# Attention-and-experts kernel: ScalarE's and TensorE's order inside a period is changed, and four of nine periods become a hardware loop

## Chip, cores and metric

One core of one Trainium2 chip. The metric is the device time in microseconds of one launch, median of three runs.

## What is computed

Two layers with a residual each, on `x` of 4 x 1024 rows of 512 numbers, float32:

```python
x = x + layernorm(attn(layernorm(x)))        # RWKV attention
x = x + layernorm(ffn(layernorm(x)))         # shared FFN + 64 routed experts, 6 per row

# attn: shifted is x moved by one row in time
xk, xv, xr = (x * m + shifted * (1 - m) for m in (mix_k, mix_v, mix_r))
k, v, r = xk @ Wk.T, xv @ Wv.T, xr @ Wr.T
out = (sigmoid(r) * rwkv(k, v)) @ Wo.T
# rwkv: per channel a running maximum, and two running sums num and den with decay exp(w)
```

The change touches the attention layer alone.

## The kernel before

The 4096 rows are cut into NT = 8 tiles of 512 (two tiles to one sequence of 1024, so even tiles start with an empty state and odd ones take it from `carry`). Channels lie in CK = 4 chunks of 128 partitions. Every engine has its own program, written by hand, and they meet through counting semaphores. The attention layer runs in periods, `period(tau, par)` for tau = 0 to 8. In period tau each engine works on up to four tiles at once:

- VectorE (DVE) does the scans of tile tau, chunk by chunk: `gaps` (L1329: the running maximum, then `k - max` at L1345), `scans` (L1349: products with `v` at L1356 and L1359, two sums by scan, denominator at L1361, and the product with `sr` at L1372), `refine` (L1374, ends with `rw` at L1386). Between these it makes the mixed inputs of tile tau+1 (`mix`, L1320, into a ring of six slots), and for tile tau+2 the differences `diff` (L1315, L1317) and the first mixes. Near the end it does `gaps(tau+1, ., 0)` and the moments of the third layernorm, `ln3(tau-1)`.
- TensorE (PE) does the output product of tile tau-1 (`output`, L544), the projections K, V and R of tile tau+1 (`project`, L537; KJ, VJ, RJ with a chunk number 0 to 3), the 16 transposes of tile tau+2 (`transposes`, L527, chunks 0 to 2 first, chunk 3 later), and KJ 0 to 2 of tile tau+2. PSUM has two banks: `even` for K, V and the transposes, `odd` for R and the output. So `transposes` of a chunk waits until ScalarE has read the V chunk out of `even` (`v_ready`, L532), KJ of tile tau+2 waits for all four `xnT_read` (L600), `output` waits until all four `r_read` have read `odd` (`r_ready`, L575), and RJ 0 waits until `y_scaled` has read it (`y_ready`, L590).
- ScalarE (ACT) does `recip` (L819), the exponentials `exps` (L808: three Relu, two Exp, five instructions at L811 to L817), `ln1_normalise(tau+2)` (L776), and reads PSUM: `k_read` (L789), `v_read` (L796), `xnT_read` (L782: the transposed tile, which `diff` needs), `r_read` (L802, a Sigmoid, which needs another function table), `y_squares` and `y_scaled` (L826, L839). `exp_table` (L857) loads the table of the exponentials again.
- GpSimd (POOL) works out the layernorm scales and adds the residual by DMA; SyncE (SP) loads `x` and stores `h` and `x1`.

`exps(tau, c)` waits for `gap_ready`, which is DVE's L1345; `scans(tau, c)` waits for `exps(tau, c)`; `v_read(tau+1, c)` overwrites `v_sb` and so waits for `r_times_v`, DVE's L1359 in `scans(tau, c)`. Each engine takes its instructions strictly in the order written, so an instruction that waits holds all behind it. Before the change `periods` (L262) is a Python loop, and all nine periods are written out with constants.

After the attention come the shared FFN, the routing, the experts and the last layernorm (from L614 on for PE).

Of the kernel before, what the change touches and what calls it, by code (L numbers as in the profile page):

```python
# [15 lines left out]
CK = C // P  # L16
# [4 lines left out]
NT = N // TT  # L21
# [19 lines left out]
KJ, VJ, RJ = range(3)  # L41
# [5 lines left out]
def sandwich(nc, t):  # L47

    ctx = ExitStack()
    with ctx:  # L50
# [210 lines left out]

        def periods(eng, period):  # L262

            for tau in range(NT + 1):
                period(tau, tau % 2)

        def experts_until(step):
# [26 lines left out]
        def has(tau, ahead):  # L294

            return not isinstance(tau, int) or 0 <= tau + ahead < NT
# [187 lines left out]
        def _(pe):  # L484
# [52 lines left out]
            def project(bank, tau, j, ck):  # L537

                pe.wait_ge(S["mixed"], 12 * tau + 4 * j + ck + 1)
                for d in range(CK):  # L540
                    mm = pe.matmul(bank[:, d, :], W(j)[:, ck, d * P:(d + 1) * P], mix_slot(4 * j + ck), start=(ck == 0), stop=(ck == CK - 1))  # L541
                mm.then_inc(S["mix_used"], 1)
# [28 lines left out]
            def period(tau, par):  # L571
                ahead, behind = has(tau, 1), has(tau, -1)
                if behind:
                    if has(tau, 0):
                        pe.wait_ge(S["r_ready"], 4 * (tau + 1))  # L575
                    else:
                        pe.wait_ge(S["y_ready"], 4 * (tau - 1))
                    for ck in range(2):
                        output(odd, tau - 1, ck)
                if ahead:  # L580
                    project(even, tau + 1, KJ, CK - 1)
                if behind:
                    for ck in range(2, CK):
                        output(odd, tau - 1, ck)
                if ahead:
                    pe.wait_ge(S["k_ready"], 4 * (tau + 2))
                    for ck in range(CK):
                        project(even, tau + 1, VJ, ck)
                    if behind:
                        pe.wait_ge(S["y_ready"], 4 * tau)  # L590
                    else:
                        pe.wait_ge(S["r_ready"], 4)
                    project(odd, tau + 1, RJ, 0)
                    if has(tau, 2):
                        transposes(even, tau + 2, *range(CK - 1))
                    for ck in range(1, CK):
                        project(odd, tau + 1, RJ, ck)
                if has(tau, 2):
                    transposes(even, tau + 2, CK - 1)
                    pe.wait_ge(S["xnT_ready"], 4 * (tau + 3))  # L600
                    for ck in range(CK - 1):
                        project(even, tau + 2, KJ, ck)
                if last(tau):

                    pe.wait_ge(S["h_loaded"], 16)
                    pe.wait_ge(S["v_ready"], CK * NT)
                    for c in range(CK):
                        h_transpose(even[:, c, :], c)
                    pe.wait_ge(S["gate_loaded"], 16)
                    logits(turn_bank, 0)  # L610
# [162 lines left out]
        def _(act):  # L773
# [86 lines left out]
            def ffn_round(q):  # L860

                act.wait_ge(S[f"raw_loaded{q}"], 16)
                act.activation(su_hi[:, q * 2048:(q + 1) * 2048], raw[q], ACT.Copy).then_inc(S["ffn_hi"], 1)
# [67 lines left out]
            def period(tau, par):  # L931
# [21 lines left out]
                if here:  # L953
                    recip(tau, 1)
                    if first(tau):
                        ffn_round(0)
                        ffn_round(1)
                    if has(tau, 2):
                        ln1_normalise(tau + 2)
                    exps(tau, 2)  # L960
                    if behind and ahead:
                        y_scaled(odd, tau - 1)
                    if last(tau):
                        y_squares(odd, tau - 1)
                        for c in range(CK):
                            h_copy(even[:, c, :], 0, c)
                    recip(tau, 2)
                    if last(tau):
                        y_scaled(odd, tau - 1)
                    if ahead:  # L970
                        for c in range(CK - 1):
                            v_read(even, tau + 1, c)
                    if has(tau, 2):
                        xnT_read(even, tau + 2, *range(CK - 1))
                    exps(tau, 3)
                    if last(tau):
                        scores(turn_bank, 0)
                        exp_table()
                    if ahead:
                        v_read(even, tau + 1, CK - 1)  # L980
                    if has(tau, 2):
                        xnT_read(even, tau + 2, CK - 1)
                    recip(tau, 3)
                if ahead:
                    for c in range(CK):
                        r_read(odd, tau + 1, c)
                    exp_table()
                    exps(tau + 1, 0)

            periods(act, period)  # L990

# [813 lines left out]
```

## Time and profile before

| what | us |
|---|---|
| median of three runs | 1248.77 |
| the three runs | 1243.22, 1253.48, 1248.77 |
| the profiled execution | 1243.22 |
| its span, first to last instruction | 1241.5 |
| PE busy in the span | 1137.4 |
| DVE busy | 873.0 |
| ACT busy | 681.3 |

1.7 us of the profiled execution lie outside its span. The attention layer takes the first 510 us, periods 2 to 5 are 57.70 us each and look alike. A time before a row is its start, counted from the span's start. A product of 512 columns in float32 shows as two records in the trace, so a projection of one chunk (4 products) is 8 records. PE's records overlap a little; what matters is from start to start.

### The profile page before, as it was taken

How to read it: one execution, taken by the hardware profiler on the slowest of the kernel's cores; microseconds unless marked ns; L12 is line 12 of the kernel's file. 1: busy time of each engine (PE TensorE's matmuls, PEld its weight loads, DVE VectorE, ACT ScalarE, POOL GpSimd, SP SyncE). 2: the span in 40 equal slices, each digit the busy share in tenths (PEclk: the TensorE clock that was granted, in tenths of full speed). 3: DMA queues.
4: the chain of work that ended last, by engine and by line, in shares of the span. 5: the costliest groups of instructions: out<-in, count | busy, mean ns of one | idle time of the engine just before them, and what ended most of it. 6: DMA issues, size and time to landing. Idle time of an engine off the chain costs nothing.

```text
span 1241.5 us, 15557 instructions
## 1 busy us (share of the span) xinstructions
PE 1137.4 (92%) x5080; PEld 782.9 (63%) x5080; DVE 873.0 (70%) x2093; ACT 681.3 (55%) x1121; POOL 296.6 (24%) x268
## 2 busy tenths in 40 slices
PE   5998999999999995979999889999998999899884
PEld 3434444444444443668888778888887887788761
DVE  4599999999999988769988944444444444444375
ACT  2466667666767766832323245565565556555343
POOL 2010202021120111200000024433443343444246
PEclk9999999999999996979999999999999999999997
DMA  8401132222222223766453058989988988987799
GB/s 323 170 4 35 16 120 34 102 34 102 41 96 34 102 60 113 169 211 233 148 189 131 5 179 242 258 238 265 252 227 259 244 234 240 256 238 187 178 312 363
DMA packets 79536, 206.22 MB, mean 166 GB/s; under 512 B 10208, under 2 KB 10336, under 8 KB 76640
## 3 DMA queue, kind: packets, MB, share of 16 engines
q1 hardware_dynamic: 59424, 156.98, 36.4%
q0 software_dynamic: 20032, 48.24, 20.5%
q8 instruction: 41, 0.67, 0.2%
q14 instruction: 39, 0.32, 0.1%
HBM read 145.93 MB, written 59.28 MB: 165 GB/s over the span
## 4 chain that ended last, share of the span: by engine, by line
PE 57%; DMA 20%; DVE 12%; issue 5%; ACT 4%; POOL 1%; POOLq 0%; SPq 0%; DVEq 0%; ACTq 0%
PE bank L541 24%; DMA ysh<-k_sb,mixf 15%; PE bank L548 8%; PE bank L678 4%; DMA xres<-h,mixf 3%; PE bank L653 2%; PE bank L654 2%; PE bank L655 2%; PE bank L635 2%; PE bank L637 2%; PE bank L636 2%; PE bank L498 2%; DMA xnd<-ysh 2%; PE bank L667 1%; DVE hb L1532 1%
## 5 line engine op out<-in xcount | busy, mean ns | idle before, releaser
L541 PE MATMUL bank<-mix_ring,weights 128*128 128x512 f32 x768 | 334.8, 593 | 6.8 <-ACT xnT L786 4.5
L541 PEld LDWEIGHTS bank<-mix_ring,weights 128*128 128x128 f32 x768 | 144.7, 190 | 185.8 <-issue 175.7
L1229 POOL DMA_INDIRECT ysh<-k_sb,mixf x64 | 111.8, 1746 | 233.7 <-DMA ysh<-k_sb,mixf 92.0
L548 PE MATMUL bank<-weights,rw 128*128 128x512 f32 x256 | 115.4, 606 | 2.2 <-ACT sr L806 2.2
L998 ACT ACTIVATE k_sb<-bank 128x512 f32<-128x512 f32 x64 | 38.2, 598 | 141.9 <-PE bank L637 141.9
L1667 DVE TENSOR_TENSOR run_max<-run_max 128x256 f32<-128x256 f32 x64 | 27.2, 426 | 112.3 <-ACT e_split L1034 109.6
L635 PE MATMUL bank<-h_high,ffn_w 128*128 128x512 f32 x256 | 102.1, 399 | 2.8 <-ACT k_sb L998 2.8
L653 PE MATMUL bank<-ffn_w,s_split 128*128 128x512 f32 x256 | 102.3, 399 | 0.1
L654 PE MATMUL bank<-ffn_w,s_split 128*128 128x512 f32 x256 | 101.1, 395 | 0.0
L655 PE MATMUL bank<-ffn_w,s_split 128*128 128x512 f32 x256 | 100.6, 393 | 0.0
L1203 POOL DMA_INDIRECT xres<-h,mixf x48 | 53.3, 1111 | 197.9 <-DVE mixf L1653 184.2
L636 PE MATMUL bank<-h_low,ffn_w 128*128 128x512 f32 x256 | 100.0, 391 | 0.0
L637 PE MATMUL bank<-h_high,ffn_w 128*128 128x512 f32 x256 | 99.9, 390 | 0.0
L1673 DVE TENSOR_TENSOR wkv_split<-wkv,xnd_split 128x1024 fp32r<-128x1024 f32 x48 | 58.8, 1225 | 52.2 <-ACT xnd_split L1042 52.1
L678 PE MATMUL bank<-xnT,wkv 128*128 128x128 f32 x768 | 94.6, 277 | 0.1
L1139 POOL TENSOR_SCALAR rstd<-mv 128x4 f32<-128x4 f32 x16 | 9.6, 600 | 343.9 <-DVE mv L1294 337.4
L548 PEld LDWEIGHTS bank<-weights,rw 128*128 128x128 f32 x256 | 49.7, 195 | 65.2 <-issue 62.2
L678 PEld LDWEIGHTS bank<-xnT,wkv 128*128 128x128 f32 x768 | 90.4, 193 | 0.3 <-issue 0.3
L1643 DVE TENSOR_TENSOR k_sb<-k_sb 128x512 f32<-128x512 f32 x64 | 44.1, 689 | 61.5 <-ACT k_sb L998 61.5
L1326 DVE SCALAR_TENSOR_TENSOR mix_ring<-xnd,vecs,xnT 128x512 f32<-128x512 f32 x96 | 70.1, 745 | 2.7 <-PE bank L541 1.8
L1050 ACT ACTIVATE k_sb<-bank,mixf 128x512 f32<-128x512 f32 x64 | 44.1, 689 | 48.6 <-PE bank L695 46.9
L693 PE MATMUL bank<-xnd_split,e_split 128*128 128x512 f32 x128 | 56.3, 440 | 10.6 <-ACT e_split L1034 6.8
(227 smaller groups left out, 2301.4 us busy)
## 6 DMA issues: line engine op xcount, KB each, us to landing
wkv<-in_w SPq DMA_DIRECT2D x96, 512.0 KB
state<-in_w SPq DMA_DIRECT2D x32, 512.0 KB
xin<-h SPq DMA_DIRECT2D x8, 1024.0 KB, 6.4
xin<-in_x SPq DMA_DIRECT2D x7, 1024.0 KB, 5.2
xres<-in_x POOLq DMA_DIRECT2D x7, 1024.0 KB, 9.1
h<-hb SPq DMA_DIRECT2D x7, 1024.0 KB, 4.3
x<-xres SPq DMA_DIRECT2D x7, 1024.0 KB, 6.6
ht<-xnT SPq DMA_DIRECT2D x7, 1024.0 KB, 8.3
```

Source lines behind the costliest of these rows:

```text
L541: mm = pe.matmul(bank[:, d, :], W(j)[:, ck, d * P:(d + 1) * P], mix_slot(4 * j + ck), start=(ck == 0), stop=(ck == CK - 1))
L548: mm = pe.matmul(bank[:, s, :], rw[:, ck, s * P:(s + 1) * P], W(3)[:, ck, :], start=(ck == 0), stop=(ck == CK - 1))
L635: pe.matmul(up_bank, hi, hT_hi[:, ck, :], start=(ck == 0), stop=False)
L636: pe.matmul(up_bank, hi, hT_lo[:, ck, :], start=False, stop=False)
L637: mm = pe.matmul(up_bank, lo, hT_hi[:, ck, :], start=False, stop=(ck == CK - 1))
L653: pe.matmul(y_bank[:, s, :], hi, w_hi, start=(j == 0), stop=False)
L654: pe.matmul(y_bank[:, s, :], hi, w_lo, start=False, stop=False)
L655: mm = pe.matmul(y_bank[:, s, :], lo, w_hi, start=False, stop=(j == SJ - 1 and k < NT - 1))
L678: mm = pe.matmul(e_up_bank[:, i * CAP:(i + 1) * CAP], w1_sb[e % WB][:, ck, i * P:(i + 1) * P], xdT[q][:, ck, :], start=(ck == 0), stop=(ck ...
L1229: pool.indirect_dma_start(t["ysh"], bass.IndirectOffsetOnAxis(ap=scatter_token[:, q:q + 1], axis=0), e_out[q], None, compute_op=ALU.add).t ...
L1326: dve.scalar_tensor_tensor(out=mix_slot(n), in0=xnd[:, ck, :], scalar=vecs[:, MK + j, ck:ck + 1], in1=xnT[:, ck, 0:TT], op0=ALU.mult, op1= ...
L1673: dve.tensor_tensor(w2_lo[e % WB], w2_sb[e % WB].rearrange("p k c -> p (k c)"), w2_hi.bitcast(F32), ALU.subtract).then_inc(S["w2_lo_ready" ...
```

## The change

`periods` writes out periods 0, 1 and 6, 7, 8, and makes periods 2 to 5 a hardware loop of two rounds with two periods each. In the loop tau is a register: each value that a wait compares with, and each DMA address, is worked out by register instructions. PE does RJ 0 and RJ 1 ahead of transposes 0 to 2, where it did RJ 0 alone. ACT does `exps(tau, 2)` ahead of `ln1_normalise(tau+2)`, `exps(tau, 3)` ahead of the first three `xnT_read`, and `exps(tau+1, 0)` ahead of the four `r_read` and the reload of the table. DVE's, POOL's and SP's orders are as they were.

```diff
--- before.py
+++ after.py
@@ -261,7 +261,12 @@
 
         def periods(eng, period):
 
-            for tau in range(NT + 1):
+            for tau in range(2):
+                period(tau, tau)
+            with eng.Fori(0, (NT - 4) // 2) as i:
+                for par in range(2):
+                    period(2 * i + 2 + par, par)
+            for tau in range(NT - 2, NT + 1):
                 period(tau, tau % 2)
 
         def experts_until(step):
@@ -590,10 +595,11 @@
                         pe.wait_ge(S["y_ready"], 4 * tau)
                     else:
                         pe.wait_ge(S["r_ready"], 4)
-                    project(odd, tau + 1, RJ, 0)
+                    for ck in range(2):
+                        project(odd, tau + 1, RJ, ck)
                     if has(tau, 2):
                         transposes(even, tau + 2, *range(CK - 1))
-                    for ck in range(1, CK):
+                    for ck in range(2, CK):
                         project(odd, tau + 1, RJ, ck)
                 if has(tau, 2):
                     transposes(even, tau + 2, CK - 1)
@@ -955,9 +961,9 @@
                     if first(tau):
                         ffn_round(0)
                         ffn_round(1)
+                    exps(tau, 2)
                     if has(tau, 2):
                         ln1_normalise(tau + 2)
-                    exps(tau, 2)
                     if behind and ahead:
                         y_scaled(odd, tau - 1)
                     if last(tau):
@@ -970,22 +976,22 @@
                     if ahead:
                         for c in range(CK - 1):
                             v_read(even, tau + 1, c)
-                    if has(tau, 2):
-                        xnT_read(even, tau + 2, *range(CK - 1))
                     exps(tau, 3)
                     if last(tau):
                         scores(turn_bank, 0)
                         exp_table()
+                    if has(tau, 2):
+                        xnT_read(even, tau + 2, *range(CK - 1))
                     if ahead:
                         v_read(even, tau + 1, CK - 1)
                     if has(tau, 2):
                         xnT_read(even, tau + 2, CK - 1)
                     recip(tau, 3)
                 if ahead:
+                    exps(tau + 1, 0)
                     for c in range(CK):
                         r_read(odd, tau + 1, c)
                     exp_table()
-                    exps(tau + 1, 0)
 
             periods(act, period)
```

Lines from L267 on are five higher in the changed kernel on PE, and up to six on ACT and DVE.

ACT, period 1, from `v_read` of chunks 0 to 2 on. L800 is `v_read`, L786 `xnT_read`, L811 to L817 are `exps(1, 3)`, L822 and L824 `recip`. Before:

```order
L800 ACTIVATE v_sb<-bank 128x512 [waits r_times_v,mix_used] x3
L786 ACTIVATE xnT<-bank 128x512 [waits turned,shift_ready]
L786 ACTIVATE xnT<-bank 128x512 [waits turned] x2
L811 ACTIVATE wkv<-wkv,vecs 128x512 [waits gap_ready]
L812 ACTIVATE wkv<-wkv,vecs 128x512
L813 ACTIVATE wkv<-wkv,vecs 128x512
L815 ACTIVATE wkv<-wkv 128x1024 [waits lifted]
L817 ACTIVATE wkv<-wkv,ceiling 128x512 [waits lifted]
L800 ACTIVATE v_sb<-bank 128x512 [waits r_times_v,mix_used]
L786 ACTIVATE xnT<-bank 128x512 [waits turned,shift_ready]
```

The same place in the changed kernel:

```order
L806 ACTIVATE v_sb<-bank 128x512 [waits r_times_v,mix_used] x3
L817 ACTIVATE wkv<-wkv,vecs 128x512 [waits gap_ready]
L818 ACTIVATE wkv<-wkv,vecs 128x512
L819 ACTIVATE wkv<-wkv,vecs 128x512
L821 ACTIVATE wkv<-wkv 128x1024 [waits lifted]
L823 ACTIVATE wkv<-wkv,ceiling 128x512 [waits lifted]
L792 ACTIVATE xnT<-bank 128x512 [waits turned,shift_ready]
L792 ACTIVATE xnT<-bank 128x512 [waits turned] x2
L806 ACTIVATE v_sb<-bank 128x512 [waits r_times_v,mix_used]
L792 ACTIVATE xnT<-bank 128x512 [waits turned,shift_ready]
```

The five instructions of `exps` have moved ahead of three `xnT_read`.

ACT, end of period 1, from the Sigmoid's table load on; sr is what `r_read` writes. Before:

```order
L806 ACT_TABLE_LOAD [waits ns_ready]
L806 ACTIVATE sr<-bank 128x512 [waits mix_used]
L806 ACTIVATE sr<-bank 128x512 [waits ns_ready,mix_used] x3
L858 ACT_TABLE_LOAD
L811 ACTIVATE wkv<-wkv,vecs 128x512 [waits gap_ready]
L812 ACTIVATE wkv<-wkv,vecs 128x512
L813 ACTIVATE wkv<-wkv,vecs 128x512
L815 ACTIVATE wkv<-wkv 128x1024 [waits lifted]
L817 ACTIVATE wkv<-wkv,ceiling 128x512 [waits lifted]
```

The same place in the changed kernel:

```order
L817 ACTIVATE wkv<-wkv,vecs 128x512 [waits gap_ready]
L818 ACTIVATE wkv<-wkv,vecs 128x512
L819 ACTIVATE wkv<-wkv,vecs 128x512
L821 ACTIVATE wkv<-wkv 128x1024 [waits lifted]
L823 ACTIVATE wkv<-wkv,ceiling 128x512 [waits lifted]
L812 ACT_TABLE_LOAD [waits ns_ready]
L812 ACTIVATE sr<-bank 128x512 [waits mix_used]
L812 ACTIVATE sr<-bank 128x512 [waits ns_ready,mix_used] x3
L864 ACT_TABLE_LOAD
```

`exps(2, 0)`, and its wait for DVE, now stands ahead of the reads that free the bank for `output`.

PE, periods 0 and 1, from the K projection of tile 1 on; L534 are the transposes, L541 projections, 4 to a chunk, L548 the output. Before:

```order
L541 MATMUL bank<-mix_ring,weights 128x512 x44
L534 MATMUL bank<-ident,xin 128x128 x12
L541 MATMUL bank<-mix_ring,weights 128x512 x12
L534 MATMUL bank<-ident,xin 128x128 x4
L541 MATMUL bank<-mix_ring,weights 128x512 x12
L548 MATMUL bank<-weights,rw 128x512 x8
```

The same place in the changed kernel:

```order
L546 MATMUL bank<-mix_ring,weights 128x512 x48
L539 MATMUL bank<-ident,xin 128x128 x12
L546 MATMUL bank<-mix_ring,weights 128x512 x8
L539 MATMUL bank<-ident,xin 128x128 x4
L546 MATMUL bank<-mix_ring,weights 128x512 x12
L553 MATMUL bank<-weights,rw 128x512 x8
```

One projection of a chunk has moved from behind the first twelve transposes to ahead of them.

## Rows read from the trace of the kernel before

**Rows 1.** Windows, one whole period: busy us of each engine (xinstructions), PEclk, DMA, GB/s
```profile
165.46:223.16 57.70, 56.95 (x146) 26.01 (x145) 54.63 (x98) 39.75 (x66) 10.01 (x11) 1.00 0.27 73
```

**Rows 2.** Timeline, PE, periods 1 and 2: start, us, line, instructions, [idle before <-releaser]
```profile
177.21 7.03 PE L548 MATMUL bank<-weights,rw 128*128 128x512 f32 x16
...
194.38 17.33 PE L541 MATMUL bank<-mix_ring,weights 128*128 128x512 f32 x40
...
211.54 1.47 PE L534 MATMUL bank<-ident,xin 128*128 128x128 f32 x12
...
212.85 10.47 PE L541 MATMUL bank<-mix_ring,weights 128*128 128x512 f32 x24
...
223.16 0.60 PE L534 MATMUL bank<-ident,xin 128*128 128x128 f32 x4
...
224.50 10.57 PE L541 MATMUL bank<-mix_ring,weights 128*128 128x512 f32 x24 [0.75 <-ACT xnT L786]
```

**Rows 3.** Timeline, ACT, same period, columns as in rows 2
```profile
198.14 2.91 ACT L779 ACTIVATE xin<-xin,offset,rstd 128x512 f32<-128x512 f32 x4
...
200.97 0.70 ACT L811 ACTIVATE wkv<-wkv,vecs 128x512 f32<-128x512 f32 x1
...
204.36 2.38 ACT L847 ACTIVATE xres<-bank,rstd 128x512 f32<-128x512 f32 x4
...
212.24 1.57 ACT L786 ACTIVATE xnT<-bank 128x512 f32<-128x512 f32 x3 [1.84 <-PE bank L534]
...
220.21 0.60 ACT L800 ACTIVATE v_sb<-bank 128x512 f32<-128x512 f32 x1 [3.02 <-DVE wkv L1359]
...
225.65 1.28 ACT L806 ACT_TABLE_LOAD   x1
...
226.94 2.06 ACT L806 ACTIVATE sr<-bank 128x512 f32<-128x512 f32 x4
```

**Rows 4.** Timeline, DVE, from the end of period 1 to that of period 2
```profile
155.18 0.69 DVE L1317 TENSOR_TENSOR xnd<-xnT 128x512 f32<-128x512 f32 x1 [0.33 <-ACT xnT L786]
...
176.22 0.69 DVE L1356 TENSOR_TENSOR wkv<-wkv,v_sb 128x512 f32<-128x512 f32 x1 [0.79 <-ACT wkv L817]
...
199.45 0.69 DVE L1345 TENSOR_TENSOR wkv<-k_sb,run_max 128x512 f32<-128x512 f32 x1
...
211.73 0.69 DVE L1345 TENSOR_TENSOR wkv<-k_sb,run_max 128x512 f32<-128x512 f32 x1
...
212.87 0.69 DVE L1317 TENSOR_TENSOR xnd<-xnT 128x512 f32<-128x512 f32 x1 [0.39 <-ACT xnT L786]
...
219.45 0.67 DVE L1359 TENSOR_TENSOR wkv<-wkv,v_sb 128x512 f32<-128x512 f32 x1
...
226.32 0.69 DVE L1345 TENSOR_TENSOR wkv<-k_sb,run_max 128x512 f32<-128x512 f32 x1
```

**Rows 5.** Timeline, period 0: PE twice, then DVE
```profile
96.08 1.54 PE L534 MATMUL bank<-ident,xin 128*128 128x128 f32 x12 [3.07 <-ACT v_sb L800]
...
119.51 7.03 PE L548 MATMUL bank<-weights,rw 128*128 128x512 f32 x16
...
98.92 0.68 DVE L1317 TENSOR_TENSOR xnd<-xnT 128x512 f32<-128x512 f32 x1
```

**Rows 6.** Timeline, end of period 6: DVE, DVE, DVE, then PE
```profile
451.69 0.69 DVE L1345 TENSOR_TENSOR wkv<-k_sb,run_max 128x512 f32<-128x512 f32 x1
...
456.57 0.69 DVE L1386 SCALAR_TENSOR_TENSOR rw<-wkv 128x512 f32<-128x512 f32 x1
...
459.80 0.69 DVE L1356 TENSOR_TENSOR wkv<-wkv,v_sb 128x512 f32<-128x512 f32 x1 [2.54 <-ACT wkv L817]
...
454.95 15.70 PE L548 MATMUL bank<-weights,rw 128*128 128x512 f32 x32 [2.15 <-ACT sr L806]
```

**Rows 7.** Timeline, ACT, start of the program
```profile
8.65 0.21 ACT L916 ACTIVATE vecs<-vecs 128x4 f32<-128x4 f32 x1 [6.58 <-DMA vecs<-in_vecs]
```

**Rows 8.** Waits of DVE, 60 to 480 us: us in total, times, longest
```profile
DVE wkv L1356 <- issue: 0.2, 1, 0.2
```

## The prediction

> **What bounds the kernel now.** I read the page first (DVE and ACT idle most of the FFN, PE 92% busy overall), then the windows of one attention period, then the timelines of PE, ACT and DVE over that period, the two odd ends (period 0 and periods 6 and 7), and last DVE's waits. The windows show PE busy for 56.95 of 57.70 us and DVE for 54.63 [rows 1]; periods 3, 4 and 5 read the same. PE's one gap in a period is 0.75 us, the copy of the last transposed chunk [rows 2]. So PE sets the pace. But DVE is no idle engine: its waits in the period are 0.79 and 0.39 us [rows 4], the remainder of its 3 us is spread as gaps of a few hundredths between dependent instructions and can't be used. DVE is some 1.2 us of waiting away from being the bound. ACT is busy 39.75 and has room, but it takes its instructions in order, so what counts there is who waits behind which instruction.
>
> **The anchor.** I call d the start of DVE's first `diff(tau+2, 0)` in a period, and give all times of the changed kernel from d. In the trace d is 212.87 (and 155.18 a period earlier) [rows 4]. From d DVE's work runs on without regard to PE, if nothing holds it:
> - end of r_times_v of chunk 3: 219.45 + 0.67 - 212.87 = 7.25
> - `gap_ready` of the next tile's chunk 0: 226.32 + 0.69 - 212.87 = 14.14
> - start of the next `scans(., 0)`: 176.22 - 155.18, less the 0.79 of waiting = 20.25
> - `gap_ready` of chunk 2: 199.45 + 0.69 - 155.18 - 0.79 = 44.17
> - `gap_ready` of chunk 3: 211.73 + 0.69 - 155.18 - 0.79 = 56.45 [all rows 4]
>
> From ACT: `exps` takes 204.36 - 200.97 = 3.39, `ln1_normalise` 200.97 - 198.14 = 2.83, `y_scaled` 2.38, a chunk copy 0.60, a table load 1.28, `r_read` 2.06 [rows 3].
>
> **Moving xnT_read behind exps(tau, 3), and RJ 1 ahead of the transposes.** These push the copy of the first transposed chunk later. Before, the transposes start at 211.54, the copy at 212.24, DVE's `diff` at 212.87: 1.33 from transposes to d. DVE had finished `gaps` of chunk 3 at 212.42 and waited 0.39 for it [rows 2 to 4]. Now (a) the copy stands behind `exps(tau, 3)`, which can't start before that `gap_ready`: d is at the earliest 56.45 + 0.05 + 3.39 + 0.63 = 60.5 after the last d. And (b) the transposes start a chunk (3.43) later on PE. DVE's own order has `diff` ahead of `refine(tau, 2)` and `scans(tau, 3)`, so these are held too. By (a) alone DVE's period becomes 60.5 instead of 57.7.
>
> What PE then waits for. Transposes of chunk 3 need `v_read` of chunk 3, which needs r_times_v: 7.25 + 0.09 + 0.60 + 0.05 = 8.0 after d. PE is there at -1.33 + 1.31 + 6.86 = 6.84 (two chunks, not three, now lie between the two groups of transposes), so it waits 1.15; before, it had 2.3 to spare (v_read done at 220.81, transposes at 223.16). That slack is what hid this chain.
>
> **exps(tau+1, 0) ahead of r_read.** PE goes on with the copy and KJ 0 to 2: 8.0 + 1.34 + 10.41 = 19.75 (224.50 - 223.16, and 177.21 + 57.70 - 224.50 [rows 2]), and wants to start `output`. `r_read` now ends at 14.14 + 0.07 + 3.39 + 1.28 + 2.06 + 0.06 = 21.0: a wait of 1.25. Before, it ended at 229.0, 5.9 ahead of PE. The gain is DVE's 0.79 of waiting for `exps`: that is already left out above.
>
> **exps(tau, 2) ahead of ln1_normalise.** ACT was free at 198.14 and filled the time until `gap_ready` (200.14) with 2.83 of `ln1_normalise` [rows 3, 4]. Now it idles until then, and `y_scaled` ends at 44.17 + 0.06 + 3.39 + 2.83 + 2.38 + 0.03 = 52.9. PE is through the V projection at 21.0 + 17.17 + 13.73 = 51.9 and waits 1.0 with RJ 0. Before, `y_scaled` ended at 206.74 and RJ 0 began at 208.1. Then two chunks, 6.86: transposes at 59.76, and d again at 59.76 + 1.33 = 61.1, later than the 60.5 of (a). The period is 61.1: 3.4 more than 57.7, as the three waits add up (1.15 + 1.25 + 1.0). No one of them is hidden by the other two, since each is behind DVE's clock.
>
> **Period 0.** PE had waited 3.07 for `v_read` ahead of the transposes [rows 5]; RJ 1 now fills that. But `xnT_read` behind `exps(0, 3)` puts d at 98.92 + 0.04 + 3.39 + 0.63 = 103.0 instead of 98.92 (DVE came there straight from `gaps`), and `output` at 103.0 + 21.0 = 124.0 instead of 119.51 [rows 5]. Then d of period 1: no wait for `y_scaled` yet, RJ 0 at 124.0 + 30.9 = 154.9, transposes 161.8, d 163.1. Four periods more of 61.1: 407.5, and `output` in period 6 at 428.5. Before it stands at 119.51 + 5 x 57.70 = 408.0. PE is 20.5 late.
>
> **Periods 6 and 7: something comes back.** There `r_read` waited for PE, and behind it stood the table load and `exps(7, 0)`; DVE waited 2.54 for it and began `scans(7, 0)` at 459.80 [rows 6]. Now `exps(7, 0)` starts at `gap_ready`, 452.38, and is over at 455.8; DVE is free at 457.26 (end of L1386): 2.5 gained. From there the chain of waits runs through DVE and ACT, not PE. PE's `output(6)` comes over 4 us later than it would, but its reader, `y_squares`, stands behind two more chunks of `exps` and has the room. Net 20.5 - 2.5 = 18.0.
>
> **The loop.** It has 258 instructions on DVE, 71 of them register work, for two periods; PE has 46 such and ACT 48. The trace of before shows no register instruction. The nearest row is a DVE instruction behind a handful of semaphore steps, 0.22 us late [rows 8]; the lower bound is nothing, as most stand behind an instruction of 0.6 to 1.3 us that is still running. No gain: no row shows an engine waiting for code before. The jumps (into the loop, back once, out) are not shown either; between 0 and the 6.58 that a tiny load takes from start to use [rows 7], three times on DVE, the engine whose time now counts. PE runs ahead of its products there and ACT has slack. I take 1 for the registers and 2 for the jumps, near the low end, since DVE's rows show only hundredths between instructions: 3, with 0 and 20 as ends.
>
> The jump is where a rule of the Trainium skill speaks against this change: "Runtime: NRT & Kernel Launch", Instruction fetch mechanics, has code fetched strictly ahead, and a taken branch to code outside of the small window held has to wait for a fetch. By "Advanced Engine Details and Errata", Control Flow Timing, the branch itself is 51 to 108 ns, and the sum would be 18.3 by that alone. No row here shows either.
>
> **The sum.** 1243.2 (profiled) + 18.0 + 3 = 1264.2. The profiled execution is the lowest of the three runs shown and 5.6 under their median; from the median it is 1269.8. I say 1268. A measurement of this kernel can tell about 1% (12.5 us) from no change.
>
> **The rivals.**
> - A, DVE absorbs it. If all of DVE's 57.70 - 54.63 = 3.07 were usable, its stall of 3.6 would cost 0.5 in a period; the tail gives 2.5 back, and it ends at about 1245 to 1251. For: the busy count. Against: DVE's waits by cause are about a third of that, the rest comes with dependent instructions and is there again.
> - B, not slower. `xnT_read` gets through in time (the transposes are the releaser of DVE's 0.39, not ACT's order), PE's 2.3 of slack covers the rest, and what is left is the 3.07 filled in period 0 and the 2.5 of the tail: 1243.2 - 5.6 = 1237.6 against the profiled run, 1243 by the median. It decides only if DVE's order had other work ahead of `diff`; it has none.
> - C, the loop dominates. Each jump holds DVE for about the 6.58 of rows 7 and the registers show: 18.0 + 20 on 1248.8, about 1287; with half of it 1277.
> - PE's clock: behind a gap of 2.15 us 32 records took 15.70, where twice 7.03 is 14.06 [rows 2, 6]: 1.6 more. The new gaps are about 1 us each, and the whole is bounded by a few of these, 0 to 5; it is inside the range.
>
> **How the numbers follow.** Forecast (three waits in a period, small loop) 0.68, A 0.14, B 0.05, C 0.13. The range 1251 to 1284 leaves out B, half of A and the far end of C. Slower by over 1%: forecast and C, 0.80; within 1%: A and most of B, 0.16; faster 0.04.
>
> **What would show it.** In the changed trace, periods of 61 us instead of 57.7; DVE waiting 3.5 to 4.5 us at L1323 (`diff`) for ACT, where it waited 0.39; PE waiting about 1 us each at L539 for `v_read`, L553 for `sr`, and L546 for `xres`; in period 7 no wait of DVE for the first `exps`. If DVE's wait at `diff` is under 1 us, (a) is wrong. If periods 2 to 5 are much longer than period 1's equivalent, it is the loop. If a period is still 57.7, the forecast is wrong altogether.

## The result, and the profile after

The changed kernel takes 1278.7 us (median, 1278.13 to 1292.84) where the kernel before takes 1249.9 (1243.22 to 1253.48): a ratio of 1.0236, 95% interval 1.0207 to 1.0267. It is 2.4% slower, 28.8 us. The 1292.84 is an execution in a slower state, and the ratio leaves it out. The forecast was slower, 1268 us in a range of 1251 to 1284: the sign holds and so does the mechanism of the moves. The size is 10.7 us short: 7.8 of it because the change costs 28.8 us and not 21, the rest because 1268 counts from about 1247 us for the kernel before.

The profiled execution of the changed kernel took 1276.52 us, 1274.6 of it the span. Where the attention layer ends is seen at PE's first product of the routing's logits (L498 before, L503 after), whose row is the best single place to compare all kernels below. PE's timeline of the kernel before, a row not shown yet (columns: start, us, engine, line, operation and tiles, records, idle before and its releaser):

```profile
487.32 7.06 PE L498 MATMUL bank<-gate_w,xnT 128*128 128x64 f32 x32 [14.92 <-ACT xnT L893]
```

And PE's timeline of the changed kernel, with the same row last:

```profile
113.93 12.29 PE L546 MATMUL bank<-mix_ring,weights 128*128 128x512 f32 x24 [0.75 <-ACT xnT L792]
126.06 7.03 PE L553 MATMUL bank<-weights,rw 128*128 128x512 f32 x16
...
280.66 7.13 PE L546 MATMUL bank<-mix_ring,weights 128*128 128x512 f32 x16 [1.12 <-ACT xres L853]
...
297.07 0.65 PE L539 MATMUL bank<-ident,xin 128*128 128x128 f32 x4 [1.10 <-ACT v_sb L806]
298.55 10.56 PE L546 MATMUL bank<-mix_ring,weights 128*128 128x512 f32 x24 [0.82 <-ACT xnT L792]
310.28 7.13 PE L553 MATMUL bank<-weights,rw 128*128 128x512 f32 x16 [1.17 <-ACT sr L812]
...
345.38 8.82 PE L546 MATMUL bank<-mix_ring,weights 128*128 128x512 f32 x16 [3.94 <-ACT xres L853]
...
439.32 7.03 PE L553 MATMUL bank<-weights,rw 128*128 128x512 f32 x16
...
490.67 16.79 PE L553 MATMUL bank<-weights,rw 128*128 128x512 f32 x32 [6.56 <-ACT sr L812]
...
516.02 7.06 PE L503 MATMUL bank<-gate_w,xnT 128*128 128x64 f32 x32 [6.81 <-ACT xnT L899]
```

The reader is to see four things. The logits start at 516.02 instead of 487.32, 28.7 us late: the attention layer alone accounts for as much as the medians differ by. (The two spans differ by 33.1; the other 4.4 lie behind this row, where no instruction was changed, and this stretch came out between 754 and 764 us over all profiled executions here, with that of the kernel before at the low end.) The three new waits are there, each about 1 us, at the lines that were forecast: `xres` 1.12, `v_sb` 1.10, `sr` 1.17 in period 3. Not every period has all three: the wait for `sr` is there in two of the five periods, those in which PE's 24 records ahead of it took 10.56 us and not 12.26. One wait stands out, 3.94 us at 345.38, and the 16 records behind it took 8.82 us instead of 7.13. And in period 0, 24 records took 12.29 us, where those of period 3 take 10.56.

Windows of the changed kernel, three periods, each from the start of `output` to the next (columns as in [rows 1]); they answer to [rows 1]:

```profile
126.06:186.71 60.65, 58.84 (x145) 26.52 (x144) 52.08 (x87) 36.80 (x63) 8.59 (x11) 0.97 0.16 35
248.47:310.28 61.81, 57.59 (x146) 25.65 (x144) 52.04 (x86) 39.71 (x67) 8.14 (x11) 1.00 0.24 69
310.28:376.95 66.67, 59.38 (x144) 26.34 (x145) 57.19 (x102) 40.10 (x67) 9.95 (x11) 0.97 0.23 63
```

A period was 57.70 us; now one written out is 60.65, one in the loop 61.81, and the one behind the loop's jump back 66.67. The other two are 61.76 and 62.37.

DVE's timeline of the changed kernel, end of period 3 and start of period 4; it answers to [rows 4]:

```profile
283.36 0.69 DVE L1351 TENSOR_TENSOR wkv<-k_sb,run_max 128x512 f32<-128x512 f32 x1
288.90 0.69 DVE L1323 TENSOR_TENSOR xnd<-xnT 128x512 f32<-128x512 f32 x1 [4.84 <-ACT xnT L792]
...
291.77 0.69 DVE L1392 SCALAR_TENSOR_TENSOR rw<-wkv 128x512 f32<-128x512 f32 x1
...
306.41 0.38 DVE L1300 BATCH_NORM_AGGREGATE mv<-stats 128x2 f32<-128x6 f32 x4 [0.15 <-DVE stats L1296]
309.67 0.69 DVE L1385 TENSOR_TENSOR wkv<-wkv 128x512 f32<-128x512 f32 x1 [2.88 <-issue]
```

DVE stands 4.84 us at `diff` for the transposed chunk, where it stood at most 0.39 before. Some 8 us of its own work stand right behind: `refine(tau, 2)`, whose data are there already, and `scans(tau, 3)`, whose exponentials ACT has ready at 287.6, 1.3 us before DVE goes on. At 309.67 it stands 2.88 us for nothing that another engine does ("issue"): this is the place where the loop jumps back, and it is the only such wait.

DVE's waits of the changed kernel, 60 to 520 us (us in total, times, longest):

```profile
DVE xnd L1323 <- ACT xnT L792: 30.4, 6, 6.4
DVE wkv L1362 <- ACT wkv L823: 5.5, 5, 1.6
DVE wkv L1385 <- issue: 2.9, 1, 2.9
...
DVE rw L1392 <- DVE wkv L1387: 1.6, 8, 0.2
```

The first row is the change's price: 30.4 us at `diff`, against three waits of up to 0.4 before. The last is register work of the loop between two dependent instructions, eight times 0.2 us: the same row is there in loop_alone, and in no kernel that is written out.

### The profile page after: what moved, and what is told of

The parts are those of the page before. It is cut to its first block, busy times and chain, and to the rows that moved or that the text cites. A ratio compares the mean times of both kernels' runs of the same rounds, so it can differ in the third digit from the quotient of the medians.

```text
span 1274.6 us, 15912 instructions
## 1 busy us (share of the span) xinstructions
PE 1153.8 (91%) x5080; PEld 786.3 (62%) x5080; DVE 873.7 (69%) x2093; ACT 682.8 (54%) x1121; POOL 293.0 (23%) x268
## 4 chain that ended last, share of the span: by engine, by line
PE 26%; DMA 20%; DVE 8%; issue 4%; ACT 3%; POOL 1%; POOLq 0%; SPq 0%; DVEq 0%; ACTq 0%
DMA ysh<-k_sb,mixf 15%; PE bank L684 4%; PE bank L659 2%; PE bank L661 2%; PE bank L660 2%; DMA xres<-h,mixf 2%; PE bank L641 2%; PE bank L643 2%; PE bank L642 2%; PE bank L503 2%; DMA xnd<-ysh 2%; PE bank L553 1%; PE bank L699 1%; PE bank L673 1%; PE bank L700 1%
## 5 line engine op out<-in xcount | busy, mean ns | idle before, releaser
L546 PE MATMUL bank<-mix_ring,weights 128*128 128x512 f32 x768 | 346.9, 609 | 13.9 <-ACT xres L853 6.9
L546 PEld LDWEIGHTS bank<-mix_ring,weights 128*128 128x128 f32 x768 | 148.4, 195 | 201.4 <-issue 194.5
L659 PE MATMUL bank<-ffn_w,s_split 128*128 128x512 f32 x256 | 103.0, 402 | 5.5 <-DVE s_split L1652 5.5
```

Source lines behind the costliest of these rows:

```text
L659: pe.matmul(y_bank[:, s, :], hi, w_hi, start=(j == 0), stop=False)
```

## The experiments

Twelve kernels, each timed against the kernel before, whose median was 1247.97 to 1249.19 in these rounds. Times are medians; "logits" is the start of the row at L498 or its counterpart, 487.32 in the kernel before and 516.02 in the changed one.

| kernel | time | ratio, 95% interval | logits |
|---|---|---|---|
| loop_alone | 1252.61 | 1.0040, 1.0012 to 1.0069 | 488.29 |
| moves_alone | 1271.66 | 1.0182, 1.0153 to 1.0211 | 507.35 |
| xnT_alone | 1267.89 | 1.0145, 1.0105 to 1.0185 | 506.97 |
| rj_alone | 1258.68 | 1.0089, 1.0058 to 1.0120 | 498.06 |
| rr_alone | 1247.34 | 0.9977, 0.9946 to 1.0008 | 487.86 |
| e2_alone | 1251.91 | 1.0006, 0.9975 to 1.0036 | 492.72 |
| moves_but_xnT | 1264.15 | 1.0102, 1.0072 to 1.0133 | 503.00 |
| moves_dve | 1247.74 | 0.9982, 0.9950 to 1.0014 | 488.41 |
| moves_loop_once | 1266.63 | 1.0154, 1.0124 to 1.0184 | 507.84 |
| all5_dve | 1259.80 | 1.0102, 1.0059 to 1.0144 | 494.78 |
| tail_alone | 1247.64 | 0.9993, 0.9971 to 1.0015 | 484.65 |
| no_bubble | 1247.59 | 0.9991, 0.9965 to 1.0016 | 486.73 |

### The change cut in two: loop_alone and moves_alone

loop_alone has the new `periods` and nothing else; moves_alone has the four moves of PE and ACT and the old Python loop.

```diff
 # loop_alone
-            for tau in range(NT + 1):
+            for tau in range(2):
+                period(tau, tau)
+            with eng.Fori(0, (NT - 4) // 2) as i:
+                for par in range(2):
+                    period(2 * i + 2 + par, par)
+            for tau in range(NT - 2, NT + 1):
                 period(tau, tau % 2)
```

> The kernel before with periods 2 to 5 as a hardware loop and nothing moved. The result's trace shows DVE waiting 2.88 us for nothing named at the loop's jump back, and DVE has about 1.2 us of waiting to give in a period. Theory (a small cost, the jump and a few register instructions): +3 to +5 us. Rival (the loop is what made the result some 11 us worse than the 18 forecast for the moves): +9 to +13. Rival (code fetched at each of three jumps): +15 or more. If the loop costs nothing: within 1.

> All four moves, all nine periods written out. Theory: +18 us by the forecast's sum, and up to +22 with PE's half-clock stretches, which the changed kernel shows in four of its periods. Rival (the moves are absorbed by DVE): +2. Rival (the loop is half of the result): +14 or less. Periods 2 to 5 should be 61.1 us each from output to output.

The moves take 20.0 us in the trace, the loop 1.0. The rival by which the loop dominates is gone. (In time loop_alone is 5.0 us slower, with 1.5 to 8.6 as its interval. Only 1.0 of it lies ahead of the logits in its trace, and where the rest lies isn't shown: the stretch behind them, 762.9 us, is as long as in kernels without a loop.) But 20.0 and 1.0 make 21, and the whole change takes 28.7: on top of the moves the loop costs 8.7. That rest needed an explanation of its own, and the last runs are for it.

Without the loop `output` starts at 125.25 and, five periods on, at 430.57: 61.06 a period, where 61.1 was forecast.

### One move alone: xnT_alone, rj_alone, rr_alone, e2_alone

```diff
 # xnT_alone, ACT
-                    if has(tau, 2):
-                        xnT_read(even, tau + 2, *range(CK - 1))
                     exps(tau, 3)
...
+                    if has(tau, 2):
+                        xnT_read(even, tau + 2, *range(CK - 1))
 # rj_alone, PE
-                    project(odd, tau + 1, RJ, 0)
+                    for ck in range(2):
+                        project(odd, tau + 1, RJ, ck)
...
-                    for ck in range(1, CK):
+                    for ck in range(2, CK):
 # rr_alone, ACT
+                    exps(tau + 1, 0)
                     for c in range(CK):
                         r_read(odd, tau + 1, c)
                     exp_table()
-                    exps(tau + 1, 0)
 # e2_alone, ACT
+                    exps(tau, 2)
                     if has(tau, 2):
                         ln1_normalise(tau + 2)
-                    exps(tau, 2)
```

> Only xnT_read of chunks 0 to 2 behind exps(tau, 3). Theory: DVE's own work plus the wait for exps and the copy makes a period of 60.5 us, with no new wait of PE for sr or xres, only for v_read (T3 then follows DVE): 5 x 2.8 + 3.2 = +17 us. Rival (it needs the transposes to be later as well, so this move alone is covered by PE's 2.3 us of slack): 0 to +3.

> Only RJ 1 ahead of the transposes. Theory: diff(tau+2, 0) is 3.4 us later, PE waits 1.15 us for v_read of chunk 3 in each of periods 1 to 5, period 0 gains about 0.8: +5 us, periods of 58.9. Rival (DVE's waiting of 1.2 us covers it): 0 to -3, with the 3.07 us of period 0 filled.

> Only exps(tau+1, 0) ahead of the four r_read. Theory: alone this costs nothing in periods 0 to 5 (r_read ends 21.0 us after DVE's first diff, PE wants the bank at 22.0) and gives 2.5 us back at the start of period 7, so -2.5 us; periods stay at 57.7. Rival (r_read is late by itself): PE waits at output in each period, +3 to +7.

> Only exps(tau, 2) ahead of ln1_normalise. Theory: y_scaled ends about 2.0 us later, PE wants it 1.4 us after its old end, so PE waits 0.7 us with RJ 0 in periods 2 to 5: +3 us. Rival (slack covers it): 0.

xnT_alone starts the logits 19.65 us late and so has nearly the whole price of the four moves by itself; its waits of DVE (60 to 480 us) begin with:

```profile
DVE xnd L1317 <- ACT xnT L786: 24.1, 6, 4.1
```

Its `output` starts at 123.08 and 427.65, 60.91 a period on average (59.24, 61.89, 60.91, 59.13 and 63.40). DVE's first `diff` of a period, the d of the forecast, comes 60.3 us after the last one on average, close to the 60.5 of step (a); the rest is where PE's clock fell in the last period.

rj_alone cost 10.7 us at the logits, twice what was expected, and PE's timeline (periods 1 and 2) shows why:

```profile
167.77 0.63 PE L534 MATMUL bank<-ident,xin 128*128 128x128 f32 x4 [1.06 <-ACT v_sb L801]
169.15 10.57 PE L541 MATMUL bank<-mix_ring,weights 128*128 128x512 f32 x24 [0.75 <-ACT xnT L787]
...
226.72 0.63 PE L534 MATMUL bank<-ident,xin 128*128 128x128 f32 x4 [1.06 <-ACT v_sb L801]
228.10 12.26 PE L541 MATMUL bank<-mix_ring,weights 128*128 128x512 f32 x24 [0.75 <-ACT xnT L787]
```

Behind the same wait of 1.06 us the same 24 records took 10.57 us in one period and 12.26 in the next. The windows of these two stretches, and of 2 us inside the second (PEclk is the third value from the end):

```profile
228.10:240.20 12.10, 12.10 (x25) 5.25 (x26) 11.75 (x24) 9.82 (x14) 2.84 (x4) 0.86 0.26 87
169.15:179.55 10.40, 10.40 (x24) 4.66 (x25) 9.99 (x22) 9.23 (x13) 1.88 (x3) 1.00 0.32 102
229.00:231.00 2.00, 2.00 (x3) 0.73 (x3) 1.93 (x6) 1.97 (x3) 0.00 (x0) 0.50 0.94 316
```

The granted clock is 1.00 (2.4 GHz) where the records took 10.57, and 0.86 where they took 12.26, since part of that stretch is at the lower level: 0.50 from 229 to 231 us (1.2 GHz). The periods of rj_alone are 58.95, 60.65, 58.94, 60.65, 58.95: 1.25 each for the wait, and 1.7 more in two of five for the clock. So the length of the wait alone doesn't tell which it will be. In period 0, behind a wait of 2.36, it was 12.26 too.

rr_alone gives back at the tail what was forecast (its logits follow its last regular `output` 2.6 us sooner), and loses 3.2 in period 0, ahead of anything that the move touches. Its PE timeline there:

```profile
96.34 2.79 PE L534 MATMUL bank<-ident,xin 128*128 128x128 f32 x12 [3.08 <-ACT v_sb L800]
98.93 12.16 PE L541 MATMUL bank<-mix_ring,weights 128*128 128x512 f32 x24
```

The transposes behind the same wait took 1.54 us in the kernel before [rows 5] and 2.79 here, and the 24 records behind them 12.16 instead of 10.47: PE's clock fell in this execution and not in that one. (The transposes took 2.79 in xnT_alone too.) In this trace the two ends cancel, and in time no difference can be told: 0.9977. In the written-out periods the move costs nothing when it stands alone (57.70).

e2_alone makes each period about 1 us longer, and 5.4 in all; its row of PE's waits, five of up to 1.1, is the wait for `y_scaled`:

```profile
PE bank L541 <- ACT xres L847: 3.9, 5, 1.1
```

Its time reads 1.0006: 5 us in a trace aren't confirmed by a median whose interval is 4 us to each side.

The four alone add up to 36 us (19.65, 10.7, 0.5, 5.4), together they take 20.0. They are not a sum.

### All but the worst one, and VectorE's order mended: moves_but_xnT, moves_dve

moves_but_xnT is moves_alone without the edit of xnT_alone. moves_dve is moves_alone with one more, on DVE:

```diff
 # moves_dve
                     gaps(tau, par, 3)
+                    refine(tau, 2)
+                    scans(tau, par, 3)
                     if has(tau, 2):
                         diff(tau + 2, 0)
                         mix(tau + 2, KJ, 0)
-                    refine(tau, 2)
-                    if has(tau, 2):
                         diff(tau + 2, 1)
                         mix(tau + 2, KJ, 1)
-                    scans(tau, par, 3)
```

> All moves but xnT_read, written out. Theory: PE still waits for v_read of chunk 3 (1.15 us), and for y_scaled now and then; exps(tau, 3) starts behind the copies. +5 to +10 us against +18 with it. Rival (xnT_read's place costs nothing, the later transposes do it all): the same as with all four moves, +18.

> All four moves, written out, and DVE does refine(tau, 2) and scans(tau, 3) ahead of diff and mix of tau+2, chunks 0 and 1. Theory (DVE's order in front of the late copy is what costs): DVE waits some 1.5 us for exps(tau, 3) instead of 4 for the copy, v_read is no longer late, and most comes back: +2 to +6 us. Rival (the cost lies in ACT's order as such, through sr and xres): +12 to +18, PE's waits for sr and xres as they are.

With `xnT_read` back in its place a period is still 61.10 (`output` at 120.70 and 426.20); only period 0 comes back (120.70 against 125.25). The logits are 15.7 us late, and neither the +5 to +10 nor the +18 had that. PE's timeline of moves_but_xnT, periods 2 and 3, has the three waits that the forecast added up:

```profile
229.07 0.63 PE L534 MATMUL bank<-ident,xin 128*128 128x128 f32 x4 [1.06 <-ACT v_sb L801]
230.44 10.57 PE L541 MATMUL bank<-mix_ring,weights 128*128 128x512 f32 x24 [0.75 <-ACT xnT L787]
242.11 7.13 PE L548 MATMUL bank<-weights,rw 128*128 128x512 f32 x16 [1.10 <-ACT sr L807]
...
274.30 7.13 PE L541 MATMUL bank<-mix_ring,weights 128*128 128x512 f32 x16 [1.03 <-ACT xres L848]
```

So there are two separate ways to 61 us: ACT's (`xnT_read` late, 60.91 alone) and PE's (transposes late, three waits, 61.10). Undoing one leaves the other. Both end at the same place: DVE's wait at `diff`, 24.1 us in all in xnT_alone and 24.8 here.

moves_dve undoes neither and brings nearly everything back: its logits start 1.1 us late instead of 20.0. Its window over one period, to hold against [rows 1]:

```profile
180.11:237.81 57.70, 56.95 (x146) 26.00 (x145) 54.48 (x96) 39.71 (x67) 10.75 (x11) 1.00 0.27 73
```

57.70 again (57.69 to 57.76 in the first three periods, 58.26 and 57.95 in the last two), and DVE has no wait at `diff` at all. The same instructions, the same order on PE and ACT: 18.9 of the 20.0 us were that DVE stood at an instruction whose data come late, with its own work behind it. That is the cause, shown by a run. Not all is free: `output` of period 1 starts at 122.35 instead of 119.51, as PE now waits 3.39 us in period 0 for DVE's K mix, and the tail gives 2.6 back. DVE's new order without the four moves was not run.

### Why the loop costs 8.7 and not 1: moves_loop_once, all5_dve

moves_loop_once has all moves and the loop in a single round (`Fori(0, 1)`, periods 4 and 5 written out), so no engine jumps back. all5_dve is the whole change with DVE's order of moves_dve.

> All four moves, and a loop of a single round: periods 2 and 3 are its body, 4 and 5 are written out behind it, so no engine jumps back. If what the loop adds on top of the moves (8.7 us in moves_alone against the change: logits start 507.35 against 516.02) is the jump back and the clock that falls behind it, this run is within 1 to 3 us of moves_alone: ratio 1.018 to 1.021, logits start 507.5 to 510. Rival, the register work between dependent instructions: half of it stays (two looped periods of four), logits start 511 to 512, ratio 1.021 to 1.023.

> The whole change, loop included, with VectorE's queue mended: refine of tile tau+2 and the scans of chunk 3 stand ahead of diff and mixes of chunks 0 and 1 of tile tau+2. If VectorE's missing slack is why the loop costs 8.7 us on top of the moves and only 1.0 alone, the loop is covered here as it was in the kernel before: ratio 0.998 to 1.005, logits start 488.5 to 491. Rival, the loop costs 8 us on top of the moves whatever VectorE's order is: logits start 497, ratio 1.005 to 1.008.

Without the jump back the logits start at 507.84, 0.5 behind moves_alone, and 1.0154 and 1.0182 are the same by their intervals. But this run took away more than the jump. Its waits of DVE, 60 to 520 us:

```profile
DVE xnd L1323 <- ACT xnT L792: 28.8, 6, 5.7
DVE wkv L1362 <- ACT wkv L823: 7.1, 6, 1.6
DVE wkv L1385 <- ACT wkv L830: 1.5, 1, 1.5
DVE mv L1300 <- DVE stats L1296: 1.1, 5, 0.5
```

The changed kernel's row of eight waits of 0.2 at L1392 is missing, and PE waits 0.75 for `xnT` in every period, where looped periods have 0.82. With a single round tau has only one value in each of the two periods, and by the trace no register work is left in them. So the run can't tell the jump from the register work; what it shows is that a loop with neither costs 0.5 at most.

The rows of the two kernels let the 8.2 us between their logits be estimated, though. From a d to the end of the next `gaps` of chunk 3, where DVE begins to wait for `diff`, DVE takes 56.2 to 56.6 us in moves_loop_once, and in the changed kernel 56.8, 57.4, 60.0 and 57.4. Less the 2.88 of the jump that is 0.5 to 0.9 more in each looped period, 2.7 in sum: register work, on the engine that has no slack left. The jump itself is 2.9, the fallen clock behind PE's wait of 3.94 is 1.7, the clock in period 5 is 0.6, and 0.25 lies ahead of the loop. A run with the register work and without the jump was not made.

My explanation by then was that the loop is cheap alone because DVE has slack there. all5_dve gives DVE its slack back, and by that should have started its logits before 491. It started at 494.78, 6.4 behind moves_dve; the rival's figure (497) was nearer, and the ratio, 1.0102, lies above both ranges. The explanation missed something, and the traces of loop_alone and all5_dve side by side show it. DVE's timeline of loop_alone, at the jump:

```profile
291.35 0.69 DVE L1384 TENSOR_TENSOR wkv<-wkv 128x512 f32<-128x512 f32 x1 [2.87 <-issue]
```

PE's timeline of loop_alone, ahead of RJ 0 of the same period:

```profile
324.24 3.70 PE L546 MATMUL bank<-mix_ring,weights 128*128 128x512 f32 x8 [0.42 <-ACT xres L852]
```

DVE's timeline of all5_dve, at the jump:

```profile
295.94 0.69 DVE L1385 TENSOR_TENSOR wkv<-wkv 128x512 f32<-128x512 f32 x1 [2.78 <-issue]
```

ACT's timeline of all5_dve, `exps(tau, 2)`, `ln1_normalise` and `y_scaled` of the same period:

```profile
322.90 0.72 ACT L817 ACTIVATE wkv<-wkv,vecs 128x512 f32<-128x512 f32 x1 [4.29 <-DVE wkv L1351]
...
326.31 2.92 ACT L785 ACTIVATE xin<-xin,offset,rstd 128x512 f32<-128x512 f32 x4
329.13 2.39 ACT L853 ACTIVATE xres<-bank,rstd 128x512 f32<-128x512 f32 x4
```

PE's timeline of all5_dve, ahead of RJ 0:

```profile
331.65 8.82 PE L546 MATMUL bank<-mix_ring,weights 128*128 128x512 f32 x16 [3.37 <-ACT xres L853]
```

The jump holds DVE as long in both, and both have the register work. In both, PE's RJ 0 waits for `y_scaled`, which stands behind `exps(tau, 2)` and so behind DVE. In loop_alone that wait is 0.42, in all5_dve 3.37: 2.95 more, and `ln1_normalise`, which the change put between the two, takes 2.92. So it is the move of e2_alone that uses up PE's slack for `y_scaled` and lets DVE's stall through to PE; and behind a wait that long PE's clock falls (8.82 us for 16 records instead of 7.13, 1.7 more). 3.37 and 1.7 are 5.1 of the 6.4; a wait of 0.82 for `y_scaled` a period earlier and 0.5 in period 0 are the rest. In the changed kernel the same place reads 3.94 and 8.82, in the period that is 66.67 us long. That `ln1_normalise` is what lets it through is read from these rows; a run with the loop and without that one move was not made.

### Two edits meant to be kept: tail_alone, no_bubble

```diff
 # tail_alone
+                    late = isinstance(tau, int) and tau == NT - 2
+                    if late:
+                        exps(tau + 1, 0)
                     for c in range(CK):
                         r_read(odd, tau + 1, c)
                     exp_table()
-                    exps(tau + 1, 0)
+                    if not late:
+                        exps(tau + 1, 0)
 # no_bubble, PE, from period 1 on
+                    if behind:
+                        project(odd, tau + 1, RJ, 1)
                     if has(tau, 2):
                         transposes(even, tau + 2, *range(CK - 1))
-                    for ck in range(1, CK):
+                    for ck in range(2 if behind else 1, CK - 1 if behind else CK):
                         project(odd, tau + 1, RJ, ck)
+                    if has(tau, 2):
+                        transposes(even, tau + 2, CK - 1)
+                    if behind:
+                        project(odd, tau + 1, RJ, CK - 1)
                 if has(tau, 2):
-                    transposes(even, tau + 2, CK - 1)
...
```

The diff of no_bubble shows PE alone. ACT has `exps(tau, 3)` and `exps(tau+1, 0)` where the whole change has them; on DVE `scans(tau, 3)` stands ahead of all `diff`, and the mixes for RJ 2 and 3 and `shift` (the shifted tile) have moved behind `refine(tau, 2)`.

> The kernel before with one edit: in period 6, where no tile follows, ScalarE's exps of chunk 0 of tile 7 stand ahead of its read of the receptance matmuls. By the term of the prediction VectorE's wait of 2.54 us for these exps goes: logits start 484.8 instead of 487.32, ratio 0.998. Rival, the receptance matmuls' bank is freed later by the exps' 1.4 us and TensorE gives it back: logits start at 486 or later, ratio 0.999 to 1.0.

> An order built from the findings, from period 1 on (period 0 as before): TensorE does matmuls RJ 0 and 1 of the next tile, transposes of chunks 0 to 2, RJ 2, transposes of chunk 3, RJ 3, then KJ; ScalarE has exps of chunk 3 ahead of the read of the transposed output and exps of chunk 0 of the next tile ahead of the receptance read; VectorE has refine and the scans of chunk 3 ahead of diff and mixes of chunks 0 and 1 of the tile after next. TensorE then does matmuls where it waited for the last scans, 0.75 us in each period: periods of 56.95 instead of 57.70 in six periods, 4.5 us, and the tail's 2.5: logits start at 480 to 481, ratio 0.994 to 0.995. Rival, another wait comes in its place (57.7 us stays): only the tail's 2.5, ratio 0.998. If TensorE's clock falls behind the split transposes, it is slower than that: 1.0 or more.

tail_alone does in the trace what the tail's term said: logits at 484.65, 2.67 earlier. In time it can't be told from nothing (0.9993). no_bubble failed: its periods are about 58.1. ACT's timeline of no_bubble, end of period 2, `exps(3, 0)` and `r_read`:

```profile
228.55 0.72 ACT L816 ACTIVATE wkv<-wkv,vecs 128x512 f32<-128x512 f32 x1 [6.05 <-DVE wkv L1355]
...
232.08 1.28 ACT L811 ACT_TABLE_LOAD   x1
233.37 2.06 ACT L811 ACTIVATE sr<-bank 128x512 f32<-128x512 f32 x4
```

PE's timeline of no_bubble, the start of `output` in period 3:

```profile
235.49 7.13 PE L548 MATMUL bank<-weights,rw 128*128 128x512 f32 x16 [1.13 <-ACT sr L811]
```

PE's idle 0.75 ahead of KJ 0 is filled, but PE then comes to `output` before `r_read` is done, since `exps(tau+1, 0)` stands ahead of it: 1.13 lost for 0.75 won. A version with that move in the tail alone would have been the next one; it wasn't run. No kernel here beats the one before by more than its interval.

## Why the prediction was right, and where its size was off

- **What bounds the kernel.** PE sets the pace and DVE is close behind it: right. DVE's stall made DVE the bound at once, and moves_dve, where DVE's stall is gone, is back at 57.70. How close (1.2 us) no run measured by itself.
- **The period, 61.1.** Measured without the loop 61.06 on average. Its three waits were forecast as 1.15, 1.25 and 1.0, and came as 1.10, 1.17 and 1.12 in period 3 of the changed kernel. DVE's wait at `diff`, forecast at 3.5 to 4.5, was 3.99 in period 0 and 4.70 to 6.40 after it. The forecast's own figures give 61.1 - 56.45 = 4.65; its 3.5 to 4.5 fits step (a) alone.
- **"No one of them is hidden by the other two."** This step was wrong, though the 61.1 was not. In the forecast's own sum the last wait alone sets the period: 52.9 + 6.86 + 1.33 = 61.1, all from d, whatever PE waited for on the way. The runs agree. Where PE loses 1.7 us to its clock ahead of `output`, its wait for `sr` is gone: moves_alone has three of five periods like that and 61.06 a period, moves_loop_once none and 61.05. And xnT_alone has 60.91 without any of the other moves. The chain of step (a) and the chain by way of PE are two roads to nearly the same number.
- **Period 0.** `output` forecast at 124.0, measured 125.25 without the loop and 126.06 with it. With the loop `diff` came at 104.00 for 103.0, as DVE had reached it 1.1 late, and `output` 22.06 behind it for 21.0: PE waited 4.84 us for `v_sb`, and its clock fell behind that (12.29 us for 24 records instead of 10.5). The forecast had the wait in it and not the clock.
- **The tail.** From `output` in period 6 to the logits 79.32 us before (487.32 - 408.00), 76.70 after (516.02 - 439.32): 2.6 back for 2.5 forecast. That DVE would not wait for the first `exps` of period 7 is right too. DVE's timeline of the changed kernel, `scans(6, 3)` and `scans(7, 0)`:

```profile
475.73 0.69 DVE L1362 TENSOR_TENSOR wkv<-wkv,v_sb 128x512 f32<-128x512 f32 x1 [1.57 <-ACT wkv L823]
...
488.51 0.69 DVE L1362 TENSOR_TENSOR wkv<-wkv,v_sb 128x512 f32<-128x512 f32 x1
```

The 1.57 belongs to period 6; the 2.54 of before [rows 6] stood at `scans(7, 0)` and is gone.

- **The moves together.** 18.0 forecast, 20.0 measured: 1.2 of the difference is period 0, 0.8 the five periods behind it.
- **The loop.** This is the term that was mis-sized: 3 forecast, 8.7 on top of the moves. The registers, taken as 1 because most of their work stands behind a running instruction, are 2.7 by the estimate above. The jumps as a stall were near (2 against 2.88, once, at the jump back). The clock that falls behind the stall (1.7) and in period 5 (0.6) was not in the term, and 0.8 of the 8.7 was there before the loop began. What failed is that the term was a number of its own: in the order of the kernel before, registers and jump together cost 1.0 at the logits, and behind the four moves 8.7. By the Trainium skill, "Runtime: NRT & Kernel Launch", Instruction fetch mechanics, a taken branch to code outside the window held waits for a fetch. The traces agree that there is a stall, with 2.87, 2.78 and 2.88 us on DVE at the jump back and nowhere else; that it is a fetch no row names.
- **PE's clock.** It was named as a rival of 0 to 5 us and left out of the sum. 24 records take 12.26 to 12.29 us in four of the changed kernel's periods instead of 10.56, but in the forecast's own places most of that falls where PE would have waited for `sr` anyway, as the 61.06 and 61.05 above show. In period 0 `r_read` was done at 125.1 and `output` began at 126.06, so about 1 us was paid there; behind the wait of 3.94 it was paid in full, 1.7.

The sum of what was off: 5.7 for the loop (8.7 less 3) and 2.0 for the moves make 7.7, and 28.8 measured less the 21 forecast is 7.8.

## What to carry to other kernels

An engine that takes its instructions in order should have no instruction with late data ahead of work that is ready: here one edit to the order of the engine that waits gave back 18.9 of 20.0 us, with the data as late as before. Edits that each make something later don't add up, and undoing one of them may bring back nothing, so find the wait that all of them feed. The price of a stall (here a loop's jump and its register work) depends on the slack behind it: before putting a loop around tuned code, look at which wait its stall would run into, and measure the two edits together.

## What the runs showed of the hardware

PE's clock fell to its lower level behind waits of 1.06 us (with four transposes and 0.75 us of idling right after) in some periods and not in others of the same kernel (rj_alone: 12.26 or 10.57 us for 24 records, 1.7 us each time), and behind 3.07 or 3.08 us in one execution and not in another (2.79 or 1.54 us for the same 12 transposes). A loop's jump back held DVE for 2.78 to 2.88 us in three kernels; no such wait was found on PE or ACT, and jumping into the loop and out of it shows in no row. The loop's register work shows on DVE as 0.2 us between two dependent instructions, eight times, and as 0.5 to 0.9 us more in each looped period; in a loop of a single round it doesn't show at all.
